# Recurrent layer: the order of two semaphore waits ahead of the product that makes the hidden state

**Profile.** The page is one execution under the profiler, slowest core; times in us unless marked ns, Lnnn a source line. Parts: engine busy times, 40 slices in busy tenths (PEclk is TensorE's granted clock), DMA queues, the critical chain, the costliest instruction groups (busy, mean ns, idle before and its releaser), DMA issues. The chain is left out here.

```text
span 4442.7 us, 143559 instructions
## 1 busy us (share of the span) xinstructions
PE 3984.7 (90%) x55713; PEld 2856.6 (64%) x55713; DVE 3491.9 (79%) x9562; ACT 2883.5 (65%) x7050; POOL 1183.3 (27%) x1032
## 2 busy tenths in 40 slices
PE   7999999996999999999997999978888888888882
PEld 5666666653665666666665777767777777777772
DVE  6999999985889889888986888846666666666666
ACT  6999999985888888888884777733333333333330
POOL 4777877762222222222221101100000000000000
PEclk9999999998999999999998999999999999999996
DMA  2222221210000000000002433411111111111115
GB/s 66 79 81 68 77 76 59 77 58 32 30 20 30 29 25 25 30 29 20 29 20 85 149 127 130 137 41 33 43 36 44 35 42 37 42 36 43 37 40 162
DMA packets 327039, 251.03 MB, mean 57 GB/s; under 512 B 172889, under 2 KB 291033, under 8 KB 324313
## 3 DMA queue, kind: packets, MB, share of 16 engines
q1 hardware_dynamic: 324824, 233.40, 18.1%
q10 hardware_dynamic: 1536, 8.39, 0.5%
HBM read 157.27 MB, written 67.12 MB: 51 GB/s over the span
## 5 line engine op out<-in xcount | busy, mean ns | idle before, releaser
L2578 PE MATMUL lstm_G_psum<-next_Whh,lstm_HT 128*32 128x192 f32 x8192 | 439.8, 332 | 254.9 <-DVE lstm_HT L2710 254.9
L2649 ACT ACTIVATE lstm_TC<-lstm_G_psum 128x192 f32<-128x192 f32 x512 | 169.9, 332 | 690.7 <-PE lstm_G_psum L2578 690.7
L1565 ACT ACTIVATE ssm_EX<-ssm_Z_psum,ssm_tok 128x256 f32<-128x256 f32 (+1 forms) x1024 | 372.6, 424 | 155.2 <-PE ssm_Z_psum L1396 85.5
L2578 PEld LDWEIGHTS lstm_G_psum<-next_Whh,lstm_HT 128*32 128x32 f32 x8192 | 213.9, 109 | 340.3 <-DVE lstm_HT L2710 306.8
L2570 PE MATMUL lstm_G_psum<-next_Wih,lstm_XT 128*32 128x192 f32 x8192 | 427.7, 327 | 0.0
L2697 DVE SCALAR_TENSOR_TENSOR lstm_AB<-lstm_TC 128x128 f32<-128x128 f32 x512 | 149.6, 292 | 290.2 <-ACT lstm_TC L2649 289.0
L616 ACT ACTIVATE g_PR<-g_S,g_nmax 128x512 f32<-128x512 f32 x512 | 368.4, 723 | 4.0 <-DVE g_nmax L751 4.0
L758 DVE COPY g_PT<-g_PT_psum 128x512 f32<-128x512 f32 x512 | 344.4, 684 | 24.0 <-PE g_PT_psum L485 19.3
L607 ACT ACTIVATE g_relu<-g_Z_psum,g_src 128x512 f32<-128x512 f32 x512 | 347.0, 685 | 17.5 <-PE g_Z_psum L478 17.4
L2872 POOL TENSOR_SCALAR lstm_rstd<-lstm_mv 128x4 f32<-128x4 f32 x32 | 7.2, 226 | 1310.0 <-DVE lstm_mv L2691 1310.0
L751 DVE CUSTOM_DVE_ANT_0 g_S<-g_Z_psum,g_relu 128x512 f32<-128x512 f32 x512 | 345.4, 684 | 8.4 <-ACT g_relu L607 6.9
(11 more groups left out here) (307 smaller groups left out, 10906.8 us busy)
## 6 DMA issues: line engine op xcount, KB each, us to landing
g_ADJ<-in_adj SPq DMA_DIRECT2D x64, 1024.0 KB, 7.2
x<-g_XO SPq DMA_DIRECT2D x64, 512.0 KB, 5.3
g_X<-in_x SPq DMA_DIRECT2D x32, 512.0 KB, 4.3
ssm_X<-x SPq DMA_DIRECT2D x32, 512.0 KB, 3.8
x<-ssm_OUT SPq DMA_DIRECT2D x32, 512.0 KB, 2.8
g_X<-x SPq DMA_DIRECT2D x32, 512.0 KB, 4.3
lstm_U<-x SPq DMA_DIRECT2D x128, 128.0 KB, 3.4
lstm_V<-lstm_U SPq DMA_DIRECT2D x128, 128.0 KB, 3.3
```

The lines of the kernel that those rows point to most:

```text
L1565: ins = act.activation(EX[h % NE][:, col:col + n], Zb[c][:, i * CHUNK:i * CHUNK + n], ACT.Exp, bias=tok[b.slot][:, i, c, h:h + 1])
L2578: ins = pe.matmul(bank[32 * j:32 * (j + 1), 0:last - first], HT[t % 2][:, 32 * kc:32 * (kc + 1)], Whh[:, kc, j, first:last], start=False, ...
```

**Timings so far.**

| | us |
|---|---|
| median of 3 timed executions | 4451.14 |
| their range | 4450.52 to 4453.53 |
| span of the profiled execution, first to last instruction | 4442.7 |
| PE busy in it (share) | 3984.7 (90%) |
| DVE busy | 3491.9 (79%) |
| ACT busy | 2883.5 (65%) |
| first and last start of the H product (512 of them) | 2942.3 to 4365.1 |

**Task.**

```python
def _lstm(x, W_ih, W_hh, b_ih, b_hh):
    x_proj = jnp.einsum('btd,gd->btg', x, W_ih) + b_ih + b_hh
    def step(carry, xp):
        h, c = carry
        gates = xp + h @ W_hh.T
        i, f, g, o = jnp.split(gates, 4, axis=-1)
        c = jax.nn.sigmoid(f) * c + jax.nn.sigmoid(i) * jnp.tanh(g)
        h = jax.nn.sigmoid(o) * jnp.tanh(c)
        return ((h, c), h)
    _, hs = jax.lax.scan(step, (h0, c0), jnp.swapaxes(x_proj, 0, 1))
    return jnp.swapaxes(hs, 0, 1)
...
x = x + _L1_ffn_ref(_layernorm(x, axis=-1), ...)   # 512 steps, batch 32, width 256
```

**Modification.** In the DVE's stream, the two waits ahead of the product that writes H change places. Before, the wait for the output gate's tanh (`to`) stood first and the one for the cell's tanh (`tc`) directly ahead of the product; now `tc` stands first and `to` directly ahead of the product. Operations, operands and the values waited for are the same.

```diff
@@ step(c, t), VectorE, recurrent phase
                 v.scalar_tensor_tensor(out=TC[(t + 1) % 2][:, 3, :], in0=AB[:, 1, :], scalar=0.5, in1=AB[:, 0, :],
                                        op0=ALU.mult, op1=ALU.add).then_inc(s["c2"], 1)
+                c.wait(v, s["tc"], S, t + 1)
                 c.wait(v, s["to"], S, t + 1)
-                c.wait(v, s["tc"], S, t + 1)
                 v.scalar_tensor_tensor(out=H[c.slot][:, t, :], in0=TO[t % 2][:, :], scalar=1.0, in1=tc[:, :],
                                        op0=ALU.add, op1=ALU.mult).then_inc(s["h"], 1)
```

**Estimate beforehand.** The prediction took the recurrent steps to be a chain of waits, not bound by any engine's throughput. Saving 0.06 us in each of 512 steps gave 4451 - 31 = 4420 us, within 4408 to 4456.

**After the run.** The edit hardly moved the run time (-0.44%).

| | before | after |
|---|---|---|
| median of 5 timed executions, us | 4451.28 | 4432.41 |
| their range | 4450.52 to 4453.53 | 4429.03 to 4434.34 |
| span of the profiled execution | 4442.7 | 4429.5 (its own time: 4431.37) |
| first to last start of the H product (511 steps) | 1422.8 | 1404.8 |
| busy time of the GpSimd operation L2878, all 32 together, us | 7.5 | 23.3 |

The kernel became 18.9 us faster: ratio 0.9956, 95% interval 0.9943 to 0.9968. The recurrent steps account for 18.0 us of it.

A forecast was written before the change was run, and what follows sets the result against it.

The forecast's parts named there:

- That reading: DVE's waits ahead of H and AB: the first of two rides on the instruction, the other is separate and holds the sequencer.
- The strongest way to the other side: At H, the wait directly ahead rides on the product; late tc becomes separate, adding 0.06 us: 4482 us; slower had chance 0.20.
- The term of 0.06 us a step: Start of H after the cell's tanh: 0.09 us less 0.03 saved each step, 512 x 0.06 = 31 us.
- whatever the product's start gains or loses by its waits reaches the end almost in full, 512 times: Recurrent steps, a chain of waits: H's saving was to reach the kernel's time almost whole, 31 us.

**Why the prediction was right on the way and the time, and where it missed.**

The kernel became 18.9 us faster (4451.3 to 4432.4), against a forecast of 31 us, to 4420, within 4408 to 4456.

Main cause of the gain: of two waits ahead of an operation on VectorE, the compiled program lets the one written first ride on the operation and makes the second an instruction of its own. If the separate one is the late one, the product that makes the hidden state (H) starts 0.102 us after the tanh that it waits for (the wait passes 0.036 us after the tanh, and the product starts 0.066 us later); if the late one rides on it, 0.032 us (medians of the trace). The change put the late wait, for the cell's tanh, first. VectorE's idle time ahead of the 512 products fell from 202.5 to 165.0 us. The prediction read this from the difference between the H product (0.09 us behind its tanh) and the two cell products (AB, one VectorE operation, 0.02 us behind its own), whose late wait stood first. That reading was right: with the waits at AB reversed in the changed kernel, AB waited 35.4 us longer in sum, and the kernel took 4449.0 us, level with the kernel before (4452.1 beside it, ratio 0.9994, 0.9985 to 1.0004). The Trainium skill's page "Perfetto Trace Analysis", section "Per-engine timelines", fits: it lets a VectorE instruction wait for its semaphore in a wait queue behind the sequencer, while a sequencer-only instruction holds the sequencer until its semaphore is there. The 0.032 and the 0.102 us agree with it.

The strongest way to the other side, that the wait directly ahead of the product rides on it and 4482 us follow, was refuted by the trace (in both kernels the semaphore waited for on the product itself is that of the wait written first) and by the time.

The term of 0.06 us a step was a little small, as it was read from starts and ends to 0.01 us: it is 0.070 us at the median and 0.073 on average, 37.5 us over 512 products. This error and the next partly cancelled: with the full 37.5 us as the saving, the forecast would have been 4414 us and further off.

The step that failed is "whatever the product's start gains or loses by its waits reaches the end almost in full, 512 times". By the medians 18.6 of the 37.5 us did not reach it; by the first and last start of H, which come from the same traces as the 37.5, 19.5:

- 15.9 us went to a hold of GpSimd by VectorE. Once in a chunk, in step 8, GpSimd makes the last of the next chunk's normalisation factors. With VectorE 0.07 us earlier, its 128x512 tensor_tensor starts 0.04 us after that GpSimd operation and not 0.11, and the operation, 0.23 us alone, ends only after the product, 0.78 us after its start, in 29 of 32 chunks. ScalarE's normalisation waits for it and stands ahead of the gates of step 9, and that step grows from 2.94 to 3.48 us. Five runs show this as the cause. With two side operations of step 8 exchanged in the changed kernel, the hold was gone and it took 4417.7 us, 14.7 less. With the side work of steps 8 to 14 moved one step later there was no hold under either order, and the two kernels (4460.4 and 4425.5 us) lay 35.0 us apart. With AB's waits reversed in the changed kernel, the steps were long again and the hold gone. With GpSimd alone delayed by 0.07 us in the kernel before, the hold appeared there and cost 20 us (4470.3 against 4450.1).
- About 4 to 5 us are lost even without the hold (4450.1 to 4417.7 is 32.4 of 37.5). The step from 8 to 9 shortens by 0.01 in place of 0.07 us, as the normalisation ends it either way: 30 x 0.06 = 1.8 us. The steps from 11 to 12 and 12 to 13 shorten by 0.03 each in the kernel without the hold, where PE also turns the next chunk's input: 30 x 0.08 = 2.4 us. What sets these three steps was read from the trace and not tried.

The Trainium skill's page "SBUF — State Buffer", section "Who interferes with whom", says that a VectorE instruction with two inputs in SBUF contends with a GpSimd instruction that reads SBUF, that their shared port pair is an exclusive lock, and that the issue order and not the shape decides who blocks. The tensor_tensor agrees with the contention (the GpSimd operation takes 0.78 us and ends 0.09 us past it). By the recorded starts, though, the later of the two wins when it comes 0.03 to 0.05 us behind; at 0.10 us and more it no longer does. The 128x64 scalar_tensor_tensor, which also reads two tiles, started 0.04 us behind and held nothing (0.23 us): there the measurement decides. A 128x128 one that started 0.13 to 0.20 us ahead of a GpSimd operation, in the graph attention, did hold it (up to 0.28 us in place of 0.20).

**What to carry to other kernels.**

Where an instruction has two waits, look in the trace for which one is a separate instruction, and let the one that arrives last be the one that rides on the instruction; here it is the one written first, and that is worth 0.07 us each time. A gain that repeats each step also shifts that engine against all others, so look, before counting it in full, at the few steps of a cycle that differ and at operations of VectorE and GpSimd that start within 0.1 us of each other. If half of a gain is missing, compare the durations of operations that nobody changed: a small one that has tripled is the sign, and exchanging two side operations gave back 15 us here.

**What the runs showed of the hardware that was not expected.**

- A GpSimd tensor_scalar on 128x4 elements took 0.23 us with a 128x512 VectorE tensor_tensor starting 0.11 us or more behind it, and 0.78 us with one starting 0.03 to 0.05 us behind it. With one starting 0.19 us ahead of it, seen once, it took 0.55 us. Each time it was held it ended 0.09 us past the tensor_tensor.
- The same GpSimd operation was not held by a VectorE scalar_tensor_tensor of 128x64 elements that started 0.04 us behind it. One of 128x128 elements held a GpSimd tensor_tensor (0.20 us alone) that started 0.13 to 0.20 us behind it, until 0.06 us past its own end.
- An extra wait instruction of VectorE that has already passed cost nothing (4432.8 with one wait, 4432.4 with two). A late one cost 0.07 us on VectorE and 0.07 us on GpSimd.
